# Handing merged columns out of PSUM in pieces, and reordering a chunk's steps, in a graph-network kernel

## Chip, cores and metric

One Trainium2 chip, one NeuronCore of it. The metric is the device time of one execution in microseconds (us), the lower the better.

## What is computed

100,000 nodes with 32 features and 50,000 edges, sorted by target node. Four graph layers stand one behind the other, and each adds its result to `x`; the first one applies three propagation steps:

```python
edge_index = jnp.stack([src, dst])
h = jnp.maximum(_layernorm(x, axis=-1), 0.0)
x = x + _L0_gnn_ref(h, edge_weight, src, dst, 3)   # 3 times: X = segment_sum(w * X[dst], src)
h = jnp.maximum(_layernorm(x, axis=-1), 0.0)
x = x + _L1_gnn_ref(h, edge_index, ...)            # two SAGE convolutions, sums over dst
h = jnp.maximum(_layernorm(x, axis=-1), 0.0)
x = x + _L2_gnn_ref(h, edge_attr_32, L2_gnn_eps, src, dst)
h = jnp.maximum(_layernorm(x, axis=-1), 0.0)
x = x + _L3_gnn_ref(h, edge_index, edge_weight)
```

## The kernel before, in words

Five engines run side by side and meet at semaphores only: SyncE (SP) and ScalarE (ACT) issue plain transfers, GpSimd (POOL) issues the indirect ones (gathers by index, scatters with addition), TensorE (PE), VectorE (DVE) and ScalarE compute. The edges lie on 128 partitions, 392 columns each, and are worked on in 14 chunks of 28 columns (`CC = 28`, `NCH = 14`); loops run over 7 pairs of chunks. Each engine works through its own instructions in program order.

The stages, in order:

- **x[dst]** (17 to 524 us). POOL gathers `x[dst]`, 28 indirect transfers for a chunk, into `g[0]` and `g[1]` by turns. Beside it DVE, ACT and PE look up for each edge where its `src` stands among the sorted targets (`search`, L968): DVE takes the even rows, ACT the odd ones (L590 to L596). In the midst of the search of chunk c + 1, DVE runs `take_dst(c)` (L1014): it waits for the gather, hands out the index list of the gather of chunk c + 2, copies `g` away and frees it, and only then waits for `mz_out` (L1022) and writes `mz[s]`, which SP stores (L270). Ahead of those stores SP's queue has 16 clears of 788 KB of the first sum table, each waited for (L261 to L263). ACT has no transfers in its search loop.
- **Three pushes** (591 to 2978 us), one for each propagation step. A chunk goes through these steps. DVE copies the indices (`srcst`); PE transposes them four columns at a time into `dup` (L776), and DVE compares each group of four with the indices themselves and with their neighbours' (`sel`, `selx`, L1133 and L1135, seven groups). In push 0 four more operations follow each group, which count repeated rows (`rep`, L1139 to L1145), then a layernorm (L1147, its square root on ACT), the messages `amsg` (L1148) and the target rows (`rows_of`). In pushes 1 and 2 the gathered rows are summed and scanned (`spread_rows`) and weighted (L1156). PE merges edges of one source within the 128 partitions: two matmuls for each of the 28 columns into `m2` in PSUM (L782, L785). ACT copies `m2` to `arow[s]` when all columns are there (L636), and POOL adds the 28 columns to the sum table in memory, one indirect transfer for a column (L478). An add waits for the landing of the adds two pairs of columns ahead of it (L474).
- What ties the chunks together in a push: DVE begins chunk n when ACT has copied chunk n - 1 (L1125); PE's transposes of a chunk stand behind the merges of the chunk before in its program; ACT copies chunk n when POOL is at the third column of chunk n - 1 (`arow_free`, L476); POOL begins chunk n when it is copied and its target rows are staged (L466, L467). In push 0, ACT's queue also loads two blocks of `x` for a chunk (448 KB each, L600), copies each (L606) and stores it as a node row (896 KB, L608), and SP clears the second sum table (L275), a piece for each chunk.
- At the end of a push POOL waits for its adds and gathers one row for each partition (`st2`, L488), from which DVE forms the carried `state` (`carried`, L1169); this stands ahead of all of the next push's work on DVE. SP loads the sums just made into `g` from the same moment on (L284).
- **Four rounds** (2978 to 5206 us) of gathers by POOL (L450) with the layers' arithmetic beside them, and **the last stage** (to 5752 us), in which POOL scatters rows to the output (L540).

Of the kernel before, what the change touches and what calls it, by code (L numbers as in the profile page):

```python
# [8 lines left out]
ALU = mybir.AluOpType  # L9
# [3 lines left out]
P = 128  # L13
# [33 lines left out]
SCALE = 1.0 / 32  # L47
HI = 2048.0
# [23 lines left out]
def gnn_kernel(nc, x, src, dst, ea, w, weights, out):  # L72
    with ExitStack() as ctx:
# [166 lines left out]
        def v3(ap, inner):  # L240
            return ap.rearrange("p (t f) -> p t f", f=inner)
# [7 lines left out]
        def _(sp):  # L249
# [10 lines left out]
            av = by_row[0].rearrange("(p n) f -> p (n f)", p=P)  # L260
            for k in range(CLEARS):  # L261
                sp.dma_start(av[:, k * ZW:(k + 1) * ZW], zeros).then_inc(adds_clear[0], 16)
                sp.wait_ge(adds_clear[0], 16 * (k + 1))  # L263
# [8 lines left out]
            av = by_row[1].rearrange("(p n) f -> p (n f)", p=P)  # L272
            for k in range(CLEARS):
                sp.wait_ge(amsg_ready, min(k + 1, NCH - 2))
                sp.dma_start(av[:, k * ZW:(k + 1) * ZW], zeros).then_inc(adds_clear[1], 16)  # L275

# [98 lines left out]
        def _(pool):  # L375
# [88 lines left out]
            def start_add(r, i, c):  # L464
                n = NCH * r + c
                pool.wait_ge(aidx_staged, i * 2 + (n + 1))  # L466
                pool.wait_ge(arow_ready, i * 2 + (n + 2))  # L467
                pool.nop(nofuse=True)
# [21 lines left out]
            def add(r, i, c):  # L490
                start_add(r, i, c)
                for k in range(CC):
                    add_column(r, i, c, k)
# [61 lines left out]
        def _(act):  # L555
# [32 lines left out]
            with act.Fori(0, PAIRS) as i:  # L588
                for c in range(2):
                    for k in range(1, CC, 2):  # L590
                        act.wait_ge(row_ready, i * (2 * CC) + (c * CC + k + 1))
                        act.wait_ge(row_act, i * CC + (c * (CC // 2) + k // 2 + 1))
                        row, spare = m2[:, (k % 4) * 512:(k % 4) * 512 + COLS], spare_a[k // 2 % 2]
                        nc.scalar.activation(spare[0], row, ACT.Sign, bias=above_of[c][:, k:k + 1], scale=1.0, accum_out=le[c][:, k:k + 1])
                        nc.scalar.activation(spare[1], row, ACT.Sign, bias=below_of[c][:, k:k + 1], scale=1.0,
                                             accum_out=lt[c][:, k:k + 1]).then_inc(row_act, 1)  # L596


# [11 lines left out]
            act.wait_ge(xz_0, 2)  # L610
            act.wait_ge(consts, 3)
# [8 lines left out]
            for r in range(PUSHES):  # L620
                if r == 1:
                    act.wait_ge(adds_clear[1], 16 * CLEARS)
                    act.wait_ge(zero_rows, 32 * len(sums))
                    act.wait_ge(dump_clear, 16)
                with act.Fori(0, PAIRS) as i:
                    for s in range(2):
                        n = NCH * r + s
                        if r == 0:
                            load_block(i, 2 * s)
                            load_block(i, 2 * s + 1)  # L630
# [53 lines left out]
        def _(pe):  # L684
# [83 lines left out]
            for r in range(PUSHES):  # L768
                with pe.Fori(0, PAIRS) as i:
                    for s in range(2):  # L770
                        n = NCH * r + s
                        pe.wait_ge(srcst_ready, i * 2 + (n + 1))
                        for q in range(TILES4):
                            pe.wait_ge(sel_ready, i * (2 * TILES4) + (TILES4 * n + q + 1))
                            for u in range(4):
                                ins = nc.tensor.transpose(dup[(s + q) % 2][:, u * P:(u + 1) * P],  # L776
                                                          srcst[:, 4 * q + u:4 * q + u + 1].to_broadcast([P, P]), ident[:, :])
                            ins.then_inc(dup_ready, 1)
                        pe.wait_ge(amsg_ready, i * 2 + (n + 1))
                        pe.wait_ge(arow_ready, i * 2 + (n + 1))  # L780
                        for k in range(CC):
                            nc.tensor.matmul(m2[:, k * F:(k + 1) * F], sel[:, k * P:(k + 1) * P], amsg[:, k * F:(k + 1) * F],  # L782
                                             start=True, stop=False)
                            j = k ^ 1
                            ins = nc.tensor.matmul(m2[:, k * F:(k + 1) * F], selx[:, k * P:(k + 1) * P], amsg[:, j * F:(j + 1) * F],  # L785
                                                   start=False, stop=True)
                        ins.then_inc(merged, 1)
# [21 lines left out]
        def _(dve):  # L809
# [18 lines left out]
            dve.sem_inc(arow_ready, 1)  # L828
# [292 lines left out]
            def push(r, i, c):  # L1121
# [3 lines left out]
                dve.wait_ge(arow_ready, i * 2 + (n + 1))  # L1125
# [4 lines left out]
                for q in range(TILES4):  # L1130
                    batch = TILES4 * n + q
                    dve.wait_ge(dup_ready, i * (2 * TILES4) + (batch + 1))
# [4 lines left out]
                    dve.wait_ge(sel_ready, i * (2 * TILES4) + (batch + 3))  # L1137
                    if r == 0:
# [37 lines left out]
            for r in (1, 2):  # L1176
                carried(state, r - 1)
                with dve.Fori(0, PAIRS) as i:
                    st.loop(i, 2 * per[r])
                    push(r, i, 0)  # L1180
                    push(r, i, 1)
                st.end(PAIRS, f"push {r}")
# [173 lines left out]
```

## Time and profile before

| | us |
|---|---|
| median of 3 runs | 5755.11 |
| lowest, highest | 5754.7, 5756.1 |
| the profiled execution | 5753.97 |
| its span from first to last instruction | 5752.3 |
| POOL busy | 4192.0 (73%) |
| DVE busy | 2984.0 (52%) |
| PE busy | 2250.0 (39%) |
| ACT busy | 782.4 (14%) |

All times are counted from the first instruction of the profiled execution. "Idle before" is the time in which the engine stood still just before an instruction, and what is named behind the arrow released it; "issue" means that nothing which the profile shows was waited for. An engine name with a q (SPq, ACTq) is the instruction queue that issues a transfer. A line number can be that of a helper: L875 is every scaled copy, L893 every operation that is split into halves.

### The profile page before, as it was taken

The page shows a single profiled execution, that of the slowest core. Times are in us where ns is not written, and L with a number is a line of the kernel's source. Part 1 is how long each engine was busy: PE and PEld are TensorE (multiplying, and loading weights), DVE is VectorE, ACT ScalarE, POOL GpSimd, SP SyncE. Part 2 cuts the span into 40 slices and gives each one's busy share as a digit, 9 for nine tenths or more (in the row PEclk, how much of TensorE's full clock was granted, in tenths as well). Part 3 has the DMA queues.
Part 4 walks back from the last instruction along what each step waited for, and adds up shares of the span by engine and source line. Part 5 has one row for each costly group of instructions (what it writes and reads, how often), then busy time and mean ns, then how long its engine had stood idle before and what let it go on. Part 6 is the DMA issues. An engine that isn't in the chain of part 4 may idle for free. (4 is left out here: it accounts for less than half of the span.)

```text
span 5752.3 us, 44720 instructions
## 1 busy us (share of the span) xinstructions
PE 2250.0 (39%) x10655; PEld 1866.2 (32%) x10655; DVE 2984.0 (52%) x5918; ACT 782.4 (14%) x1610; POOL 4192.0 (73%) x3563
## 2 busy tenths in 40 slices
PE   5553546453776534766602223333233322220000
PEld 3332545452765534655501222222122212210000
DVE  8776564643333313333207886555466668884331
ACT  4442000000000000000001221122122212220000
POOL 6774677776788885888887776777577767755777
PEclk8776555555555555555555556666555556555555
DMA  5111333343223222332222221111111112212110
GB/s 175 39 39 40 76 63 64 70 80 58 27 28 28 22 9 32 34 28 22 15 20 73 76 76 50 51 51 51 35 47 51 50 43 64 64 54 68 48 48 9
DMA packets 294590, 283.91 MB, mean 49 GB/s; under 512 B 214186, under 2 KB 246352, under 8 KB 294400
## 3 DMA queue, kind: packets, MB, share of 16 engines
q0 software_dynamic: 245280, 63.27, 13.8%
q1 hardware_dynamic: 41040, 174.91, 8.6%
q10 hardware_dynamic: 8192, 44.96, 2.1%
q14 instruction: 62, 0.51, 0.0%
q8 instruction: 16, 0.26, 0.0%
HBM read 155.39 MB, written 135.27 MB: 51 GB/s over the span
## 5 line engine op out<-in xcount | busy, mean ns | idle before, releaser
L478 POOL DMA_INDIRECT adds<-xs,aidxst x1176 | 1842.1, 1566 | 605.4 <-issue 474.5
L450 POOL DMA_INDIRECT g<-sums,idxst x1176 | 1171.5, 996 | 381.7 <-issue 381.7
L782 PE MATMUL m<-xs 128*128 128x32 f32 x2352 | 723.4, 401 | 466.6 <-DVEq L1157 242.1
L782 PEld LDWEIGHTS m<-xs 128*128 128x128 f32 x2352 | 640.6, 332 | 483.4 <-DVEq L1157 253.4
L785 PE MATMUL m<-xs 128*128 128x32 f32 x2352 | 722.5, 401 | 0.0
L785 PEld LDWEIGHTS m<-xs 128*128 128x128 f32 x2352 | 642.5, 333 | 0.0
L695 PE MATMUL tp<-identx,ah 128*128 128x128 f32 x784 | 178.5, 382 | 1152.7 <-DVE ah L1067 1152.6
L695 PEld LDWEIGHTS tp<-identx,ah 128*128 128x128 f32 x784 | 145.7, 208 | 1222.8 <-DVE ah L1067 1160.0
L776 PE MATMUL tp<-identx,srcst 128*128 128x128 f32 x1176 | 315.3, 431 | 572.0 <-DVE srcst L875 392.8
L540 POOL DMA_INDIRECT out_dram<-g,idxst x392 | 396.5, 1011 | 151.1 <-issue 123.7
L701 PE MATMUL m<-hid,wts 128*128 128x512 f32 x448 | 306.3, 776 | 488.4 <-ACT hid L564 488.4
L450 POOL DMA_INDIRECT g<-in_x_dram,idxst x392 | 381.1, 972 | 130.9 <-issue 130.9
L450 POOL DMA_INDIRECT g<-adds,idxst x392 | 385.3, 983 | 124.8 <-issue 124.8
L776 PEld LDWEIGHTS tp<-identx,srcst 128*128 128x128 f32 x1176 | 215.1, 218 | 661.2 <-issue 398.3
L558 ACT ACTIVATE sd<-var,lneps 128x28 f32<-128x28 f32 x154 | 48.9, 318 | 2043.1 <-DVE var L1050 2043.0
L758 PE MATMUL m<-xs 128*128 128x392 f16 x784 | 215.9, 383 | 198.3 <-DVE xs L987 111.0
L875 DVE TENSOR_SCALAR srcst<-src_i 128x28 f32 x42 | 11.2, 266 | 537.2 <-ACT xs L636 536.2
L636 ACT ACTIVATE xs<-m 128x896 f32<-128x896 f32 x42 | 38.5, 917 | 1847.6 <-PE m L785 1043.0
L710 PEld LDWEIGHTS m<-wts,hid 128*128 128x128 f32 x1568 | 251.8, 234 | 77.9 <-issue 61.3
L875 DVE TENSOR_SCALAR idxst<-gidx 128x28 int32 (+1 forms) x58 | 11.1, 193 | 492.9 <-DMA g<-sums,idxst 410.2
L701 PEld LDWEIGHTS m<-hid,wts 128*128 128x128 f32 x448 | 93.6, 260 | 509.5 <-ACT hid L564 509.4
L710 PE MATMUL m<-wts,hid 128*128 128x64 f32 (+1 forms) x1568 | 243.6, 313 | 0.0
(200 smaller groups left out, 4313.7 us busy)
## 6 DMA issues: line engine op xcount, KB each, us to landing
adds<-late SPq DMA_DIRECT2D x32, 788.0 KB, 3.7
adds<-dl ACTq DMA_DIRECT2D x28, 896.0 KB, 4.2
g<-adds SPq DMA_DIRECT2D x28, 896.0 KB, 4.6
dl<-adds SPq DMA_DIRECT2D x28, 896.0 KB, 4.6
sums<-late SPq DMA_DIRECT2D x56, 448.0 KB, 2.5
adds<-xs,aidxst POOLq DMA_INDIRECT x1176, 3.0
g<-sums,idxst POOLq DMA_INDIRECT x1176
e<-sums SPq DMA_DIRECT2D x42, 448.0 KB, 3.5
```

Source lines behind the costliest of these rows:

```text
L450: pool.indirect_dma_start(g[s][:, k * width:(k + 1) * width], None, tab, bass.IndirectOffsetOnAxis(idxst[s][:, k:k + 1], 0)).then_inc(g_fu ...
L478: pool.indirect_dma_start(adds[r][:, :], bass.IndirectOffsetOnAxis(aidxst[s][:, k:k + 1], 0), arow[s][:, k * F:(k + 1) * F], None, bounds_ ...
L540: pool.indirect_dma_start(out[:, :], bass.IndirectOffsetOnAxis(idxst[s][:, k:k + 1], 0), g[s][:, k * F:(k + 1) * F], None, bounds_check=N ...
L558: nc.scalar.activation(sd[:, :], var[:, :], ACT.Sqrt, bias=lneps[:, :], scale=1.0 / F).then_inc(sd_ready, 1)
L636: nc.scalar.activation(arow[s], m2[:, 0:W], ACT.Copy).then_inc(arow_ready, 1)
L695: ins = nc.tensor.transpose(tp[q % 2][:, u * P:(u + 1) * P], ah[:, (col[q] + u) * P:(col[q] + u + 1) * P], ident[:, :])
L701: nc.tensor.matmul(m1[q % 2][:, 0:n * P], w1b, aht[q % 2][:, 0:n * P], start=True, stop=True).then_inc(m1_ready, 1)
L710: ins = nc.tensor.matmul(m2[:, (col[q] + u) * width:(col[q] + u + 1) * width], h1t[q % 2][:, u * P:(u + 1) * P], rhs, start=True, stop=True)
L758: nc.tensor.matmul(m2[:, u * 512:u * 512 + COLS], of_e, t[:, 0:COLS], start=n == 0, stop=n == 1)
L776: ins = nc.tensor.transpose(dup[(s + q) % 2][:, u * P:(u + 1) * P], srcst[:, 4 * q + u:4 * q + u + 1].to_broadcast([P, P]), ident[:, :])
L782: nc.tensor.matmul(m2[:, k * F:(k + 1) * F], sel[:, k * P:(k + 1) * P], amsg[:, k * F:(k + 1) * F], start=True, stop=False)
L785: ins = nc.tensor.matmul(m2[:, k * F:(k + 1) * F], selx[:, k * P:(k + 1) * P], amsg[:, j * F:(j + 1) * F], start=False, stop=True)
```

## The change

Five things are done together.

1. **Pieces.** The merged columns lie in `m2` with 8 columns to a bank of 512 (`BANK = 8`, `PIECES = 4`: 8, 8, 8 and 4 columns). PE signals `merged` after each piece and waits for `arow_ready` piece by piece; ACT copies and signals each piece by itself. POOL begins the first chunk of a push with its first piece and waits again ahead of columns 8, 16 and 24; the other chunks wait for all four pieces, as before.
2. **What DVE waits for.** It begins a chunk without waiting for the copy of the chunk before, and waits instead for the merges of the chunk before, piece by piece, ahead of the comparisons that overwrite `sel`, and for the last piece ahead of `amsg`.
3. **The count of repeats in push 0** leaves the loop of comparisons and stands behind the messages.
4. **The carried state** in pushes 1 and 2 is formed in the first chunk behind its comparisons, no longer ahead of the push; the first pair of chunks is written out ahead of the loop for it.
5. **Moved transfers.** SP's 16 clears of the second sum table stand right behind the 16 of the first, ahead of the `mz` stores. ACT's loads of `x` blocks stand at the head of each chunk of its search loop, and the copies and node stores at the chunk's end.

```diff
@@ SP, ahead of the mz stores
-            av = by_row[0].rearrange("(p n) f -> p (n f)", p=P)
-            for k in range(CLEARS):
-                sp.dma_start(av[:, k * ZW:(k + 1) * ZW], zeros).then_inc(adds_clear[0], 16)
-                sp.wait_ge(adds_clear[0], 16 * (k + 1))
+            for r in range(2):
+                av = by_row[r].rearrange("(p n) f -> p (n f)", p=P)
+                for k in range(CLEARS):
+                    sp.dma_start(av[:, k * ZW:(k + 1) * ZW], zeros).then_inc(adds_clear[r], 16)
+                    sp.wait_ge(adds_clear[r], 16 * (k + 1))
@@ SP, behind the mz stores
-            for k in range(CLEARS):
-                sp.wait_ge(amsg_ready, min(k + 1, NCH - 2))
-                sp.dma_start(av[:, k * ZW:(k + 1) * ZW], zeros).then_inc(adds_clear[1], 16)
@@ POOL
-                pool.wait_ge(arow_ready, i * 2 + (n + 2))
+                pool.wait_ge(arow_ready, i * (2 * PIECES) + PIECES * (n + 1) + (1 if c == 0 else PIECES))
...
                 for k in range(CC):
+                    if c == 0 and k and k % BANK == 0:
+                        pool.wait_ge(arow_ready, PIECES * (NCH * r + 1) + k // BANK + 1)
                     add_column(r, i, c, k)
@@ ACT, search loop
             with act.Fori(0, PAIRS) as i:
                 for c in range(2):
+                    load_block(i, 2 * c)
+                    load_block(i, 2 * c + 1)
                     for k in range(1, CC, 2):
...
+                    node_block(i, 2 * c)
+                    node_block(i, 2 * c + 1)
@@ ACT, pushes
-                        act.wait_ge(merged, i * 2 + (n + 1))
                         act.wait_ge(arow_free, i * 2 + (n + 1))
-                        nc.scalar.activation(arow[s], m2[:, 0:W], ACT.Copy).then_inc(arow_ready, 1)
-                        if r == 0:
-                            node_block(i, 2 * s)
-                            node_block(i, 2 * s + 1)
+                        for p in range(PIECES):
+                            act.wait_ge(merged, i * (2 * PIECES) + (PIECES * (n + 1) + p + 1))
+                            wdt = min(BANK, CC - BANK * p) * F
+                            nc.scalar.activation(arow[s][:, p * BANK * F:p * BANK * F + wdt], m2[:, p * 512:p * 512 + wdt],
+                                                 ACT.Copy).then_inc(arow_ready, 1)
@@ PE, merges
-                        pe.wait_ge(arow_ready, i * 2 + (n + 1))
                         for k in range(CC):
-                            nc.tensor.matmul(m2[:, k * F:(k + 1) * F], sel[:, k * P:(k + 1) * P], amsg[:, k * F:(k + 1) * F],
+                            if k % BANK == 0:
+                                pe.wait_ge(arow_ready, i * (2 * PIECES) + (PIECES * n + k // BANK + 1))
+                            at = k // BANK * 512 + k % BANK * F
+                            nc.tensor.matmul(m2[:, at:at + F], sel[:, k * P:(k + 1) * P], amsg[:, k * F:(k + 1) * F],
                                              start=True, stop=False)
...
-                        ins.then_inc(merged, 1)
+                            if k % BANK == BANK - 1 or k == CC - 1:
+                                ins.then_inc(merged, 1)
@@ DVE, push
-                dve.wait_ge(arow_ready, i * 2 + (n + 1))
+                def last_merged(piece):
+                    dve.wait_ge(merged, i * (2 * PIECES) + (PIECES * n + piece + 1))
                 copy(srcst[:, :], src_i[:, of(i, c)]).then_inc(srcst_ready, 1)
...
                 for q in range(TILES4):
+                    last_merged(4 * q // BANK)
...
-                    dve.wait_ge(sel_ready, i * (2 * TILES4) + (batch + 3))
-                    if r == 0:
+                if r == 0:
+                    xn = layernorm(v3(xd[:, of(i, c, F)], F), ln_base[0], i, 2, c)
+                    last_merged(PIECES - 1)
+                    done(V.scalar_tensor_tensor(am, xn, 0.0, bc(wt[:, of(i, c)], F), ALU.max, ALU.mult))
+                    dve.sem_inc(amsg_ready, 1)
+                    dve.wait_ge(sel_ready, i * (2 * TILES4) + (TILES4 * n + TILES4 + 2))
+                    for q in range(TILES4):
                         done(V.tensor_tensor(lowsel, sel[:, 4 * q * P:4 * (q + 1) * P], low, ALU.mult))
...
-                if r == 0:
-                    xn = layernorm(v3(xd[:, of(i, c, F)], F), ln_base[0], i, 2, c)
-                    done(V.scalar_tensor_tensor(am, xn, 0.0, bc(wt[:, of(i, c)], F), ALU.max, ALU.mult))
-                    dve.sem_inc(amsg_ready, 1)
                     rows_of(i, c)
                 else:
+                    if carry_in is not None:
+                        carried(state, carry_in)
                     dve.wait_ge(g_in[s], i * 16 + 16 * (PAIRS * (r - 1) + c // 2 + 1))
...
+                    last_merged(PIECES - 1)
                     by_columns(lambda t: V.tensor_tensor(am[:, t, :], sq_tf[:, t, :], wb[:, t, :], ALU.mult))
@@ DVE, pushes 1 and 2
-                carried(state, r - 1)
-                with dve.Fori(0, PAIRS) as i:
+                push(r, 0, 0, r - 1)
+                push(r, 0, 1)
+                with dve.Fori(0, PAIRS - 1) as i:
```

## Rows read from the trace of the kernel before

**Rows 1.** Stretches: us; busy us of PE, PEld, DVE, ACT, POOL; clock; DMA; GB/s
```profile
17.50:523.40 505.90, 269.42 (x1962) 163.09 (x1962) 375.37 (x1232) 243.06 (x792) 381.09 (x392) 0.78 0.23 68
591.10:1356.90 765.80, 410.76 (x1819) 377.87 (x1817) 416.36 (x830) 46.99 (x58) 574.92 (x364) 0.50 0.38 70
1461.40:2141.20 679.80, 409.50 (x1819) 376.96 (x1817) 212.61 (x413) 22.47 (x26) 568.76 (x365) 0.50 0.29 24
```
**Rows 2.** Timeline in x[dst]: start us, us, engine, line, operation, [idle before <-releaser]
```profile
9.32 72.82 SPq L262 DMA_DIRECT2D adds<-late  x16
85.56 79.53 SPq L270 DMA_DIRECT2D adds<-late  x4
...
121.04 0.59 ACT L594 ACTIVATE xs<-m,xs 128x392 bf16<-128x392 f32 x1 [6.72 <-PE m L759]
...
198.33 0.95 POOL L450 DMA_INDIRECT g<-in_x_dram,idxst  x1 [0.31 <-issue]
...
524.85 0.63 DVE L875 TENSOR_SCALAR xd<-g 128x896 f32<-128x896 f32 x1 [18.33 <-DMA g<-in_x_dram,idxst]
```
**Rows 3.** Timeline of POOL in push 0
```profile
591.08 1.63 POOL L478 DMA_INDIRECT adds<-xs,aidxst  x1 [67.73 <-issue]
...
601.69 1.54 POOL L478 DMA_INDIRECT adds<-xs,aidxst  x1 [3.12 <-DMA adds<-xs,aidxst]
```
**Rows 4.** Timeline of all engines through one chunk of push 0
```profile
1002.63 0.18 DVE L875 TENSOR_SCALAR srcst<-src_i 128x28 f32 x1 [23.15 <-ACT xs L636]
...
1028.31 1.09 DVE L1046 TENSOR_REDUCE s<-xd 128x28 f32 x1 [0.20 <-DVE rep L1145]
...
1035.20 1.09 DVE L1148 SCALAR_TENSOR_TENSOR xs<-sq,wt 128x896 f32<-128x896 f32 x1
...
1036.40 0.64 PE L782 MATMUL m<-xs 128*128 128x32 f32 x2 [16.05 <-DVEq L1149]
...
1060.55 0.92 ACT L636 ACTIVATE xs<-m 128x896 f32<-128x896 f32 x1 [27.02 <-PE m L785]
...
1062.44 1.54 POOL L478 DMA_INDIRECT adds<-xs,aidxst  x1 [3.75 <-ACT xs L636]
```
**Rows 5.** Timeline of all engines at the start of push 1
```profile
1416.87 0.19 DVE L1171 TENSOR_TENSOR state<-st 128x32 f32<-128x32 f32 x1 [83.74 <-DMA st<-adds,idx]
...
1428.30 1.79 DVE L1102 TENSOR_TENSOR late<-g 128x224 f32<-128x224 f32 x4
...
1435.33 0.64 PE L782 MATMUL m<-xs 128*128 128x32 f32 x2 [8.65 <-DVEq L1157]
...
1459.47 0.92 ACT L636 ACTIVATE xs<-m 128x896 f32<-128x896 f32 x1 [99.22 <-PE m L785]
...
1461.39 1.56 POOL L478 DMA_INDIRECT adds<-xs,aidxst  x1 [49.57 <-ACT xs L636]
```
**Rows 6.** Timeline of DVE at the start of push 0
```profile
531.31 0.18 DVE L875 TENSOR_SCALAR srcst<-src_i 128x28 f32 x1 [0.35 <-DVE epos L1041]
...
556.95 1.09 DVE L1046 TENSOR_REDUCE s<-xd 128x28 f32 x1 [0.20 <-DVE rep L1145]
...
566.84 0.18 DVE L875 TENSOR_SCALAR aidxst<-dst_i 128x28 int32 x1
```
**Rows 7.** Landing of POOL's adds (L478) in push 0, then in push 1
```profile
DMA to landing us min/median/max: 2.9/3.1/9.2
...
DMA to landing us min/median/max: 2.9/3.0/4.9
```
**Rows 8.** Lines: ACT's copy of an `x` block; busy us, mean ns, idle before
```profile
L606 ACT ACTIVATE dl<-ah 128x896 f32<-128x896 f32 x28 | 26.5, 945 | 8.8 <-ACT dl L606 8.8
```
**Rows 9.** The `mz` line, 60 to 180 us: duration ns, first and last start
```profile
L1023 DVE TENSOR_TENSOR late<-xd,epos x4: 1092/1092/1093, 73.1 to 163.4; 128x896 f32 x3, 128x896 f32<-128x896 f32 x1
```
**Rows 10.** DMA issues of push 0: count, KB each, us to landing
```profile
adds<-dl ACTq DMA_DIRECT2D x28, 896.0 KB, 4.2
...
ah<-in_x_dram ACTq DMA_DIRECT2D x26, 448.0 KB, 6.4
```

More of the change, by code:

```diff
@@ L47 @@
 SCALE = 1.0 / 32
+BANK = 8
+PIECES = -(-CC // BANK)
 HI = 2048.0
@@ L271, in _ @@
                 sp.nop(nofuse=True)
-            av = by_row[1].rearrange("(p n) f -> p (n f)", p=P)
-            for k in range(CLEARS):
-                sp.wait_ge(amsg_ready, min(k + 1, NCH - 2))
-                sp.dma_start(av[:, k * ZW:(k + 1) * ZW], zeros).then_inc(adds_clear[1], 16)
             for r in (1, 2):
@@ L585, in _ @@
             xv = x.rearrange("(p n) f -> p (n f)", p=P)
[L588 to L596, printed above, removed]
             def load_block(i, b):
@@ L610, in _ @@
             act.wait_ge(xz_0, 2)
+            with act.Fori(0, PAIRS) as i:
+                for c in range(2):
+                    load_block(i, 2 * c)
+                    load_block(i, 2 * c + 1)
+                    for k in range(1, CC, 2):
+                        act.wait_ge(row_ready, i * (2 * CC) + (c * CC + k + 1))
+                        act.wait_ge(row_act, i * CC + (c * (CC // 2) + k // 2 + 1))
+                        row, spare = m2[:, (k % 4) * 512:(k % 4) * 512 + COLS], spare_a[k // 2 % 2]
+                        nc.scalar.activation(spare[0], row, ACT.Sign, bias=above_of[c][:, k:k + 1], scale=1.0, accum_out=le[c][:, k:k + 1])
+                        nc.scalar.activation(spare[1], row, ACT.Sign, bias=below_of[c][:, k:k + 1], scale=1.0,
+                                             accum_out=lt[c][:, k:k + 1]).then_inc(row_act, 1)
+                    node_block(i, 2 * c)
+                    node_block(i, 2 * c + 1)
             act.wait_ge(consts, 3)
@@ L628, in _ @@
                         if r == 0:
-                            load_block(i, 2 * s)
-                            load_block(i, 2 * s + 1)
                             root(ln_base[0], i, 2, s)
@@ L779, in _ @@
                         pe.wait_ge(amsg_ready, i * 2 + (n + 1))
-                        pe.wait_ge(arow_ready, i * 2 + (n + 1))
                         for k in range(CC):
-                            nc.tensor.matmul(m2[:, k * F:(k + 1) * F], sel[:, k * P:(k + 1) * P], amsg[:, k * F:(k + 1) * F],
+                            if k % BANK == 0:
+                                pe.wait_ge(arow_ready, i * (2 * PIECES) + (PIECES * n + k // BANK + 1))
+                            at = k // BANK * 512 + k % BANK * F
+                            nc.tensor.matmul(m2[:, at:at + F], sel[:, k * P:(k + 1) * P], amsg[:, k * F:(k + 1) * F],
                                              start=True, stop=False)
                             j = k ^ 1
-                            ins = nc.tensor.matmul(m2[:, k * F:(k + 1) * F], selx[:, k * P:(k + 1) * P], amsg[:, j * F:(j + 1) * F],
+                            ins = nc.tensor.matmul(m2[:, at:at + F], selx[:, k * P:(k + 1) * P], amsg[:, j * F:(j + 1) * F],
                                                    start=False, stop=True)
-                        ins.then_inc(merged, 1)
+                            if k % BANK == BANK - 1 or k == CC - 1:
+                                ins.then_inc(merged, 1)
             pe.wait_ge(weights_in, 16)
@@ L827, in _ @@
             dve.sem_inc(sel_ready, 2)
-            dve.sem_inc(arow_ready, 1)
+            dve.sem_inc(arow_ready, PIECES)
+            dve.sem_inc(merged, PIECES)
             dve.sem_inc(arow_free, 2)
@@ L1119, in _, with push @@
             dve.wait_ge(low_ready, 1)
-            def push(r, i, c):
+            def push(r, i, c, carry_in=None):
                 s, n = c % 2, NCH * r + c
                 am = v3(amsg, F)
-                dve.wait_ge(arow_ready, i * 2 + (n + 1))
+                def last_merged(piece):
+                    dve.wait_ge(merged, i * (2 * PIECES) + (PIECES * n + piece + 1))
                 copy(srcst[:, :], src_i[:, of(i, c)]).then_inc(srcst_ready, 1)
@@ L1176, in _ @@
             for r in (1, 2):
-                carried(state, r - 1)
-                with dve.Fori(0, PAIRS) as i:
+                push(r, 0, 0, r - 1)
+                push(r, 0, 1)
+                with dve.Fori(0, PAIRS - 1) as i:
                     st.loop(i, 2 * per[r])
-                    push(r, i, 0)
-                    push(r, i, 1)
-                st.end(PAIRS, f"push {r}")
+                    push(r, i, 2)
+                    push(r, i, 3)
+                st.end(PAIRS - 1, f"push {r}")
             for s in range(2):
```

## Prediction

> **What bounds the kernel now.** I read the busy times by stretch first, then POOL's timeline at the chunk borders, then one chunk across all engines, and last the two places where a push starts.
>
> In x[dst] POOL issues its 392 gathers without a pause: 505.9 us, 381 busy and the rest a gap of about 0.3 us at each [rows 1]. The search beside it is done early: after its last chunk DVE stands 18.3 us until the last gather has landed [rows 2]. So this stage lasts as long as POOL issues.
>
> In push 1 POOL again goes without a pause. From the first add of its first chunk to that of its last, 13 chunks take 679.8 us, 52.3 each [rows 1]. In push 0 the same 13 take 765.8, 58.9 each, though POOL is busy for only 6.2 us more in all of them. POOL waits there twice in a chunk: 3.7 us ahead of the first add, for ACT's copy [rows 4], and about 3 us at the fifth, for the landing of adds [rows 3]. The reader is to see that the first wait ends with a copy: POOL doesn't set the period there. What does is a ring through three engines [rows 4]: DVE starts the chunk at 1002.6, has compared and counted by 1028.3, layernorm and messages end at 1036.3, PE merges from 1036.4 to about 1060.5, ACT copies until 1061.5, POOL starts at 1062.4 and DVE takes up the next chunk. That ring is 59 us long, and the landing wait inside POOL's chunk is hidden by it.
>
> A push starts with POOL idle. Push 0's first add is at 591.1, after 67.7 us without one [rows 3]. In push 1 the add comes at 1461.4 after 49.6 us: state at 1416.9, comparisons until 1428.3, scan and weights, merges from 1435.3, copy at 1459.5 [rows 5].
>
> **Push 0, the period.** Moving the count behind the messages takes it out of the ring. From `srcst` to layernorm DVE needs 25.6 us with the count (531.3 to 556.95) [rows 6] and about 10.9 without, since in push 1 that part lies between 1417.4 (the state's end and a gap of 0.3) and 1428.3 [rows 5]. The count is thus 14.7 us, and stands beside the merges (24.1 us) [rows 4]. PE's transposes of the next chunk still come behind the merges in its program, so comparisons do not overlap them; that part of the change brings nothing by itself. The ring becomes 24.1 (merges) + 10.9 + 8.1 (layernorm, messages) = 43 us, and the copy leaves it. DVE's own work in a chunk stays 416.4 / 13 = 32 us [rows 1]. Both are under 52, so POOL becomes the bound. Its period is push 1's 52.3, plus (574.9 - 568.8) / 13 = 0.5, because single adds are longer in push 0: 52.8. I count the wait at the fifth add as gone: adds land in up to 9.2 us in push 0 and in up to 4.9 in push 1 [rows 7], and what stands only in push 0 are ACT's stores and loads and SP's clears, which leave it. 13 periods: 765.8 - 13 x 52.8 = **79 us less**. Its bounds are 52.3 (86 less) and, if 2.9 us at the fifth add stay, 55.7 (42 less).
>
> **Push 0, the start.** DVE does the same work in another order, so `aidxst` is staged at 567.0 as before [rows 6]. Messages are there 14.7 us sooner, at 550.2, and the first 8 columns are merged 8/28 x 24.1 = 6.9 us later. Their copy is of 256 columns, not 896, so under the 0.92 us of the whole one [rows 4]; I take 0.3, by the columns. That is 557.5, so the staging decides: first add at 567.0 + 1.0 (as from a copy's end to an add, 1061.5 to 1062.4) = 568, **23 us less**. Eight adds take 15 us and eight columns' merges 7, so the waits at columns 8, 16, 24 cost nothing. Chunk 1 follows: transposes at 574.3, messages at 593.3, merged at 617.4; POOL wants it at 568 + 52.8 = 620.8. It is in time by 3 us.
>
> **Pushes 1 and 2, the start.** The comparisons of the first chunk need nothing of the push before, and PE and DVE are through some 50 us before POOL ends; they leave the path: 10.9 us. POOL then starts with the first piece: 20 columns' merges (17.2) and 0.6 of the copy go. Together 28.7 us: first add at 1432.7. But chunk 1 now meets the ring. Merges of chunk 0 would end at 1424.4 + 24.1 = 1448.5, then 10.9 of transposes and comparisons, 7.0 of scan and weights (1428.3 to 1435.3) [rows 5], 24.1 of merges, 1.3 until POOL: 1491.8. POOL is ready for it at 1432.7 + 52.3 = 1485.0. A new wait of 6.8 us at the head of chunk 1, hidden today because the first add stands behind all merges. Net 21.9 a push, **44 us less** for two. From chunk 2 on the ring gains 10 us a chunk on POOL.
>
> **The moved transfers.** They cost nothing in the pushes and must be hidden in x[dst]. ACT: two copies of 0.95 [rows 8] and the issues of two stores and two loads, about 4 us a chunk, at the end of a search chunk, where ACT stands idle 6.7 us until the next chunk's first odd row [rows 2]. I cost it at zero; without that cover it would lengthen a search that has room of some 6 us a chunk (36 of gathers against 30: four `mz` lines from 73.1 to 163.4) [rows 9].
>
> SP's is the queue to watch. 16 clears and what is beside them take from 9.3 to 85.6 us [rows 2], 4.8 each, with a large copy in their first third; the second 16 stand ahead of the `mz` stores. `take_dst(2)` at about 133 waits for the first of those. I put 65 us for 16 more (bounds 57 and 76, the latter the same again) and some for ACT's stores: the store lands at about 158, and DVE stands 25 us. This hits nothing at once, because `g` is freed and the next index list given ahead of that wait. The next `take_dst` follows at 158 + 30 = 188, and the gather that needs it starts at 198.3 [rows 2]. DVE catches up 6 us a chunk and is level long before the last, where 18 us are to spare. Cost zero, with 10 us of room; for each us that the store lands after 168, a us is lost.
>
> Last, bandwidth: the Trainium skill, "DMA: Bandwidth & Descriptors", section "Issuing engines are not separate DMA queues", says that transfers of all issuing engines run on the same 16 DMA engines and interleave. The landing of adds in push 0 agrees [rows 7]; by that rule alone the moved transfers delay landings in x[dst] as they do in push 0 now, and no more.
>
> **Sum.** 79 + 23 + 44 = 146. Against the profiled execution: 5753.97 - 146 = 5608. The median of the runs is 1.1 us above it, so **5609**. Nothing behind push 2 changes.
>
> **Rivals.**
> 1. *The clears hold up the search beyond its room.* For it: 16 serial waits more on a queue whose first store is waited for; ACT's stores, 4.2 us each to landing [rows 10], come between. If they stretch three chunks' worth, the store lands at 161.8 + 4 + 17 = 183, and POOL stands 15 us once: 5624. Against: the copy that slowed the first 16 is not there again. Chance 0.17.
> 2. *The fifth add goes on waiting.* Were the late landing due to POOL's own start after a pause, 2.9 us stay in each chunk of push 0: + 38, 5647. Against: push 1's first chunk also starts after a pause and has no such wait. 0.05.
> 3. *PE goes faster.* It runs at a granted clock of 0.50 in the pushes and 0.78 in x[dst] [rows 1]. At the higher of its levels (2.4 against 1.2 GHz) merges take half: the wait of 6.8 goes and first pieces come 3.4 sooner, 20 us for two pushes: 5589. For it: work follows more closely at the starts. Against: 60% busy in push 1 and still 0.50. 0.03.
> 4. *Slower: transfers and gathers share x[dst] one after the other.* The moved ones, counted singly, are 28 stores of 4.2, 14 pairs of loads of 6.4 and 16 clears of 4.8 us, 284 us in all [rows 2, 10]. If none of it could run beside the gathers, x[dst] would last 284 us longer: 5609 + 284 = 5893. It decides from half of that, 146 us, on. Against: the first two chunks' gathers ran beside 16 clears, and POOL issued without a pause; DMA engines are 23% busy in the stage [rows 1]. 0.04.
> 5. *The pieces and the early comparisons do nothing* (another wait keeps DVE or POOL at the whole chunk): only the period and the start of push 0 remain, 44 less of a gain: 5653. 0.04.
>
> **How the numbers follow.** Forecast 0.67, rivals 0.17, 0.05, 0.03, 0.04, 0.04. The forecast's own bounds: period 52.3 (- 6), no wait at chunk 1 (- 14), so 5589; upward, some us in x[dst] and a period of 53.5 (+ 10), so 5622. With rival 1 up to a store that lands at 195 (+ 27) the range is 5589 to 5640; rivals 2, 4 and 5 are left out (0.13). What a measurement here can tell from no change is 0.2%, 11.5 us. All cases but rival 4 are faster by more: faster 0.95, slower 0.04, same 0.01.
>
> **What would show it.** In the profile after: first add of push 0 at 568, its period 52.8, no wait at the fifth add; in push 1 the first add some 21 us after the state gather was issued, a wait of 6 to 7 us at the second chunk and none later; a long DVE wait ahead of the third `mz` line, and POOL's gathers still ending near 523. Wrong would be: waits of POOL for ACT's copies past chunk 1, a pause between gathers, or search rows waiting for ACT at chunk borders.

## The result, and the profile after

| | before | after |
|---|---|---|
| median of the runs, us | 5754.9 (4 runs) | 5628.4 (4 runs) |
| ratio, 95% interval | | 0.9772 (0.9758 to 0.9785) |
| both kernels once more (experiment 1), us | 5753.0 | 5615.8, ratio 0.9765 (0.9749 to 0.9781) |
| the profiled execution, us | 5753.97 | 5615.07 |

One of the four executions behind the median of 5628 was disturbed and took 6507 us; the ratio leaves it out.

The forecast was 5609 with a range of 5589 to 5640, and 5608 for the profiled execution. The stretches of [rows 1], over the same work in the changed kernel (x[dst], then the first 13 chunks of pushes 0 and 1; stretch, its us, busy us of PE, PEld, DVE, ACT, POOL, granted clock, DMA share, GB/s):

```profile
17.10:528.90 511.80, 266.12 (x1962) 160.80 (x1962) 375.22 (x1233) 267.81 (x820) 379.37 (x392) 0.79 0.48 166
572.70:1265.90 693.20, 423.75 (x1879) 389.18 (x1878) 421.74 (x847) 28.94 (x74) 582.19 (x365) 0.50 0.24 9
1341.50:2026.40 684.90, 431.41 (x1922) 397.44 (x1921) 214.79 (x430) 28.43 (x69) 567.19 (x364) 0.50 0.29 24
```

In push 0 the 13 chunks last 693 us, not 766: POOL's waits are gone, though it is busy for 582 us where it was 575. x[dst] lasts 5.9 us longer and its DMA engines are busy 48% of the time, not 23%. Push 1 is 5 us longer behind its first add. Here are POOL's chunk borders on its timeline, which answer to [rows 3], [rows 4] and [rows 5] (start us, us, operation, idle before):

```profile
203.07 1.46 POOL L449 DMA_INDIRECT g<-in_x_dram,idxst  x1 [5.39 <-DVEq L1029]
...
572.70 1.63 POOL L477 DMA_INDIRECT adds<-xs,aidxst  x1 [43.84 <-DVE aidxst L883]
...
580.21 1.54 POOL L477 DMA_INDIRECT adds<-xs,aidxst  x1 [0.30 <-issue]
...
947.32 1.54 POOL L477 DMA_INDIRECT adds<-xs,aidxst  x1 [0.30 <-issue]
...
1319.66 1.03 POOL L487 DMA_INDIRECT st<-adds,idx  x1 [2.38 <-issue]
1341.52 1.56 POOL L477 DMA_INDIRECT adds<-xs,aidxst  x1 [20.83 <-ACT xs L642]
...
1399.61 1.54 POOL L477 DMA_INDIRECT adds<-xs,aidxst  x1 [6.43 <-issue]
```

Seven readings, from the top: a pause between two gathers of x[dst] that was not there; the first add of push 0, released by the staging of its rows; its fifth add, with no wait for landings; a chunk of push 0 that begins 0.30 us behind the last add of the chunk before, where 3.6 stood; the state gather; the first add of push 1, 20.8 us behind it where 49.6 stood; and a new wait of 6.4 us at that push's second chunk.

From these points, and the same ones in push 2, the gain of the profiled execution is accounted for. First add of push 0: 591.1 to 572.7, 18.4 less. Its 13 periods: 72.6 less. From the last chunk of push 0 to the first add of push 1: 104.5 to 75.6, 28.9 less, and into push 2 29.1 less. Inside push 1 5.1 more, inside push 2 6.0 more. Together 137.9 of the 138.8 us between the two spans; behind push 2 nothing changed that matters.

The start of push 1 on DVE and ACT shows why, against [rows 5]:

```profile
1326.01 0.19 DVE L1188 TENSOR_TENSOR state<-st 128x32 f32<-128x32 f32 x1 [99.44 <-DMA st<-adds,idx]
1326.24 1.80 DVE L1110 TENSOR_TENSOR late<-g 128x224 f32<-128x224 f32 x4
...
1330.93 1.95 DVE L1173 TENSOR_TENSOR xs<-sq,wt 128x224 f32<-128x224 f32 x4 [0.15 <-DVE state L1115]
...
1340.13 0.38 ACT L642 ACTIVATE xs<-m 128x256 f32<-128x256 f32 x1 [122.68 <-PE m L791]
```

The sum over rows (L1110) follows the state at once; the comparisons stood between them before. The first copy is one of 256 columns, 0.38 us, and comes 7.2 us after the messages, not 24.

In x[dst] SP's queue and the third `mz` line answer to [rows 2]:

```profile
8.95 149.44 SPq L266 DMA_DIRECT2D adds<-late  x32
161.91 42.34 SPq L274 DMA_DIRECT2D adds<-late  x4
...
165.62 1.09 DVE L1031 TENSOR_TENSOR late<-xd,epos 128x896 f32 x1 [34.71 <-DMA adds<-late]
...
530.41 0.63 DVE L883 TENSOR_SCALAR xd<-g 128x896 f32<-128x896 f32 x1 [19.13 <-DMA g<-in_x_dram,idxst]
```

The 32 clears end 76 us later than the 16 did, the first `mz` store goes out at 161.9, and DVE stands 34.7 us for it. Before the last gather DVE still stands 19.1 us: the search caught up, but the 5.4 us that POOL paused are not caught up, since POOL is the bound of the stage.

A second delay stands between that store and POOL's pause. DVE hands out the next index list at 201.6, which is 35.9 us behind the third `mz` line, and 7.4 of them are a pause where its loop goes on to the next pair of chunks. With ACT's transfers back in push 0 (experiment 4) the same pause is 3.3 us, and in the kernel before it is 3.3 as well; here is the changed kernel and then that of experiment 4:

```profile
190.54 0.75 DVE L982 TENSOR_SCALAR xs<-tp,floor 128x512 f16<-128x512 f32 x1 [7.41 <-issue]
```
```profile
167.97 0.75 DVE L983 TENSOR_SCALAR xs<-tp,floor 128x512 f16<-128x512 f32 x1 [3.28 <-issue]
```

In the profiles taken of experiments 1, 2, 3, 5 and 9, which all have ACT's transfers beside the search, the pause is 6.5 to 7.2 us. The profile names nothing that ends it, so its cause stays open.

### The profile page after: what moved, and what is told of

It is laid out like the page before. It is cut to its first block and busy times, and to the rows that moved or that the text cites. A ratio compares the mean times of both kernels' runs of the same rounds, so it can differ in the third digit from the quotient of the medians.

```text
span 5613.5 us, 44910 instructions
## 1 busy us (share of the span) xinstructions
PE 2239.8 (40%) x10655; PEld 1861.4 (33%) x10655; DVE 2965.2 (53%) x5918; ACT 795.7 (14%) x1736; POOL 4196.1 (75%) x3563
## 5 line engine op out<-in xcount | busy, mean ns | idle before, releaser
L1146 DVE TENSOR_TENSOR xs<-tp,srcst 128x512 f32<-128x512 f32 x294 | 202.1, 687 | 287.3 <-PE tp L780 285.0
L642 ACT ACTIVATE xs<-m 128x256 f32<-128x256 f32 (+1 forms) x168 | 51.4, 360 | 1923.5 <-POOLq L474 1269.1
```

The lines of the kernel that those rows point to most:

```text
L642: nc.scalar.activation(arow[s][:, p * BANK * F:p * BANK * F + wdt], m2[:, p * 512:p * 512 + wdt], ACT.Copy).then_inc(arow_ready, 1)
L1146: V.tensor_tensor(v3(sel[:, 4 * q * P:4 * (q + 1) * P], P), v3(dup[(s + q) % 2][:, :], P), bc(srcst[:, 4 * q:4 * q + 4], P), ALU.is_equal)
```

## Experiments

Two theories stood against each other on three questions: what shortened the period of push 0 (the count moved behind the messages, or the moved transfers), what made x[dst] longer (the order in SP's queue, or bandwidth), and what the starts of the pushes gain from which part.

### 1. The changed kernel again

No edit.

> The changed kernel once more. Its four first times lay at 5615 to 5630 us apart from one disturbed run, while the kernel before kept within 4 us. Theory: the spread comes from x[dst], where DVE stands until the first mz store behind 32 clears has landed (34.7 us in the profile, POOL 5.4 us late): times between 5612 and 5632, and in the profile a longer run shows a longer wait ahead of the third mz line, with the gap between two gathers longer by the same. Rival: the spread is the drift of another stage: then x[dst] ends near 529 in any profile, and another stage is longer.

Measured: 5614.7 to 5621.9, median 5615.8, profile with a pause of 4.4 us between the gathers and a DVE wait of 34.8. Here the times of the changed kernel lie no further apart (7.3 us) than those of the kernel before (6.9). The profile taken here was of the shortest run, so no long run was looked into, and kernels without the wait behave both ways (experiments 2 and 3). What made the longer times of the first runs was not found.

### 2. Clears back in push 0

```diff
-            for r in range(2):
+            for r in range(1):
...
+            for k in range(CLEARS):
+                sp.wait_ge(amsg_ready, min(k + 1, NCH - 2))
+                sp.dma_start(av[:, k * ZW:(k + 1) * ZW], zeros).then_inc(adds_clear[1], 16)
```

> The changed kernel with the second table's clears back behind the mz stores, one for each chunk of push 0. Theory: the 5.4 us that POOL loses between two gathers in x[dst] go, DVE's 34.7 us wait goes, first add of push 0 at 567; the clears in push 0 land beside adds whose waits have slack: about 5609, and a spread of a few us. Rival: a clear delays the adds of its chunk and POOL, now the bound in push 0, waits about 3 us in each of 14 chunks: 5650.

Measured: 5613.6 (5612.9 to 5614.5). POOL's pause in x[dst] is gone, the gathers end at 521, the first add of push 0 is at 565.0, which is 7.7 us sooner. In push 0 one wait stands against that:

```profile
1077.76 1.59 POOL L481 DMA_INDIRECT adds<-xs,aidxst  x1 [4.27 <-DMA adds<-xs,aidxst]
```

No other add of push 0 waits more than 1 us for a landing: a single clear beside a chunk's adds costs no wait, and only where the last clears go out in a bunch do landings come 4.3 us late, once. Moving the clears was worth nothing that the runs show: the medians are 5613.6 without and 5615.8 with it.

### 3. One clear behind each `mz` store

```diff
-            for r in range(2):
+            for r in range(1):
...
                     sp.dma_start(edge_rows[2][:, ...], mz[s]).then_inc(mz_out[s], 16)
+                    sp.dma_start(av1[:, bass.ds(i * (2 * ZW) + s * ZW, ZW)], zeros).then_inc(adds_clear[1], 16)
```

> The changed kernel with one clear of the second table behind each mz store in x[dst], the last two behind the loop. Theory: no clear stands ahead of an mz store that is waited for, so DVE's long wait and POOL's 5.4 us go while push 0 stays free of transfers: 5609, spread of a few us. Rival (bandwidth, not the order in SP's queue, makes x[dst] longer): 5615 or more, gathers of the stage end at 529 as in the changed kernel.

Measured: 5611.6 (5608.3 to 5619.1); no pause between gathers, they end at 522.4. Nearly the same bytes move in the same stage (164 GB/s over it, where the changed kernel has 166), so the pause came from the order in SP's queue and not from a lack of bandwidth for the gathers. The spread of 11 us stayed, against the expectation.

### 4. ACT's loads, copies and stores back in push 0

```diff
-                    load_block(i, 2 * c)
-                    load_block(i, 2 * c + 1)
...
-                    node_block(i, 2 * c)
-                    node_block(i, 2 * c + 1)
... in the pushes, for r == 0
+                            load_block(i, 2 * s)
+                            load_block(i, 2 * s + 1)
...
+                            node_block(i, 2 * s)
+                            node_block(i, 2 * s + 1)
```

> The changed kernel with ACT's x loads, copies and node stores back in push 0. Theory: POOL sets the period of push 0 now, so the wait at the fifth add (about 3 us, hidden before by the ring) comes back and is paid: 53.3 to 56 us a chunk, about 40 us in 14 chunks, less some 5 us in x[dst] where the clears land sooner: 5650. Rival (the landing wait came from POOL's pause, not from the stores): period stays at 53.3, total about 5610.

Measured: 5641.6 (5639.1 to 5643.0), 26 above the changed kernel where 35 were expected. A wait for landings is back in each of the 13 chunks, from the fourth on at the seventh add and not the fifth. ACT's copy now waits for POOL to reach the third column of the chunk before it, and the stores behind the copy go out some 2 and 4 us after that (853.5 and 855.1, in a chunk that POOL began at 849.9); in the kernel before, the copy came ahead of POOL's first add:

```profile
863.92 1.60 POOL L477 DMA_INDIRECT adds<-xs,aidxst  x1 [3.27 <-DMA adds<-xs,aidxst]
```

The period is 55.6 where it was 53.3. What had been hidden in the kernel before is paid once POOL sets the pace. And without ACT's transfers beside them the 32 clears were through sooner: the first `mz` store goes out at 143.9, 58 us later than in the kernel before and not 76, DVE stood 17.0 us for it, not 34.7, and POOL had no pause. It takes both, clears and ACT's transfers, to use up the search's room.

### 5. Only the moves, in the kernel before

The diff's parts for SP and for ACT's loops, and nothing else.

> The kernel before with only the transfers moved: all 32 clears ahead of the mz stores, ACT's loads, copies and node stores in its search loop. Theory: push 0 stays bound by its ring of DVE, PE and ACT, 59 us a chunk, since the wait at the fifth add was hidden in it; ACT's queue is clear but it was no part of the ring. x[dst] gets the 5 us of the changed kernel. So no gain: 5753 + 5 = 5758, the period of push 0 at 58.9. Rival (the moved transfers carry the gain of push 0): 5700 or less, period near 53.

Measured: 5756.4, ratio 1.0008 (0.9998 to 1.0018): no gain, and 5 us more that the interval does not tell from none. In push 0 the wait at the fifth add went and came back at the chunk's first:

```profile
203.55 1.45 POOL L447 DMA_INDIRECT g<-in_x_dram,idxst  x1 [6.55 <-DVEq L1018]
...
1009.47 1.54 POOL L475 DMA_INDIRECT adds<-xs,aidxst  x1 [6.13 <-ACT xs L636]
```

6.1 us where 3.6 and 2.9 stood; the period stays at 58.9. This is the ring of [rows 4], shown by taking away what was hidden in it. POOL pauses before every chunk here and no landing wait follows, which is also against rival 2.

### 6. Only the order and the pieces

Experiments 2 and 4 together: both kinds of transfers in push 0.

> The changed kernel with both kinds of transfers back in push 0: the new order of the steps and the pieces alone. Theory: x[dst] ends at 523 as before, first add of push 0 at 567, 24 sooner; the period of push 0 is POOL's 53.3 plus the wait of about 3 us for landings that ACT's stores cost when nothing hides it (55.6 where only they were put back), and one more such wait of 4 us where SP's clears bunch up; pushes 1 and 2 start as in the changed kernel. 5642 + 3 = 5645. With the moves alone at 5756 (before: 5752) the two parts do not add: - 107 and + 4 alone, - 137 together. Rival (the parts add): 5611.

Measured: 5645.8 (5644.4 to 5648.3), ratio 0.9816. With experiment 5 the table is complete: order and pieces alone give 106 us, moves alone give nothing (5 us more, within the interval), both give 137. The moves are worth 30 us, and only with the rest.

### 7. The count of repeats back between the comparisons

```diff
-                    dve.wait_ge(sel_ready, i * (2 * TILES4) + (TILES4 * n + TILES4 + 2))
-                    for q in range(TILES4):
-                        done(V.tensor_tensor(lowsel, ...
...
                     V.tensor_tensor(v3(selx..., ALU.is_equal).then_inc(sel_ready, 1)
+                    dve.wait_ge(sel_ready, i * (2 * TILES4) + (batch + 3))
+                    if r == 0:
+                        done(V.tensor_tensor(lowsel, ...
```

> The changed kernel with the count of repeats back between the comparisons of push 0, all else as changed. Theory: the ring of push 0 is 24.1 + 25.6 + 8.1 = 57.8 us again, longer than POOL's 53.3, so the period goes to 58 and POOL waits some 5 us a chunk for ACT's copy: 13 x 4.6 = 60 more and the first add up to 5 later: 5675 to 5680. Rival (not the count but the early start and the pieces shorten the ring): period stays below 55, 5640 or less.

Measured: 5703.6 (5699.7 to 5707.6): 88 above the changed kernel. The period is the expected ring, 57.9, with 5.6 us of waiting in each chunk. I had expected 5675 to 5680. The first add came 9.7 us later and not up to 5, though 2.5 of them are a longer pause in x[dst]. The rest of what I missed stands at the second chunk:

```profile
582.37 1.63 POOL L477 DMA_INDIRECT adds<-xs,aidxst  x1 [50.69 <-issue]
...
657.00 1.54 POOL L477 DMA_INDIRECT adds<-xs,aidxst  x1 [22.21 <-ACT xs L642]
...
1004.25 1.54 POOL L477 DMA_INDIRECT adds<-xs,aidxst  x1 [5.56 <-ACT xs L642]
```

With the first piece handed out early, the second chunk starts from 16 us less of a lead, and all of that comes back as a wait: 22.2, of which 5.6 is that of every chunk. The gain of an early first add lasts only where the ring is shorter than POOL's chunk. Moving the count is what does this in push 0.

### 8. POOL waits for all pieces in the first chunk

```diff
-                pool.wait_ge(arow_ready, i * (2 * PIECES) + PIECES * (n + 1) + (1 if c == 0 else PIECES))
+                pool.wait_ge(arow_ready, i * (2 * PIECES) + PIECES * (n + 1) + PIECES)
```

> The changed kernel, but POOL waits for all four pieces in the first chunk of a push as in the others. Theory: first adds of pushes 1 and 2 come 17 us later, and the 6.4 us wait at the second chunk goes, so + 11 each; in push 0 the merges end 8 us behind the staging of the rows, so + 8 there: 5615 + 30 = 5645. Rival (the wait at the second chunk is of another source and stays): 5658.

Measured: 5647.4 (5642.0 to 5650.6), 32 above.

```profile
1364.81 1.56 POOL L477 DMA_INDIRECT adds<-xs,aidxst  x1 [37.73 <-ACT xs L640]
...
1417.37 1.54 POOL L477 DMA_INDIRECT adds<-xs,aidxst  x1 [0.30 <-issue]
```

The first add of push 1 comes 37.7 us behind the state gather, 16.9 later, and the wait at the second chunk is gone. In push 0 the first add is at 579.2, 6.5 later, of which 2.3 are a longer pause in x[dst].

### 9. The carried state ahead of the push

```diff
-                push(r, 0, 0, r - 1)
+                carried(state, r - 1)
+                push(r, 0, 0)
```

> The changed kernel with the carried state formed ahead of a push's first chunk, as before. Theory: transposes and comparisons of the first chunk of pushes 1 and 2 wait again for the state, so each first add comes 10.9 us later (31.7 us after the state gather in place of 20.8); the ring from that add to the second chunk is unchanged, its wait stays at 6.4: 5615 + 22 = 5637. Rival (g's load, not the comparisons, is last at the start): below 5620.

Measured: 5640.2 (5633.0 to 5644.3), 24 above. The first add is 31.3 us behind the state gather, 10.5 more, and the wait at the second chunk stays:

```profile
207.00 1.45 POOL L449 DMA_INDIRECT g<-in_x_dram,idxst  x1 [11.92 <-DVEq L1029]
...
1356.76 1.56 POOL L477 DMA_INDIRECT adds<-xs,aidxst  x1 [31.29 <-ACT xs L642]
...
1414.86 1.54 POOL L477 DMA_INDIRECT adds<-xs,aidxst  x1 [6.43 <-issue]
```

The profile taken here also has the longest pause in x[dst] of all, 11.9 us, behind a DVE wait of 40.3.

### 10. No count of repeats

The count of push 0 is left out and `rep` set to one, so all rows of that push go to spare rows.

```diff
-                        done(V.tensor_tensor(lowsel, ...
-                        done(V.tensor_reduce(rep..., v3(lowsel, P), ...
...
+            done(V.memset(rep[:, :], 1.0))
```

> The changed kernel without the count of repeated rows in push 0 (its result is set to one, so all rows of that push go to spare rows); the rest runs. Theory: single adds are longer while DVE works on tiles in SBUF (adds of push 0: 44.9 us busy a chunk with the count beside them, 43.2 in the last two chunks where DVE is done): the period of push 0 falls from 53.3 to about 52.4, 12 us in 13 chunks; the first add comes with the first piece, 9 us sooner, and 6 of them return as a wait at the second chunk, since the ring of 43 us now starts with the add: 5615 - 12 - 3 = 5600. Rival (adds of push 0 are longer for another reason, their targets or the memory): the period stays at 53.3, 5612.

Measured: 5603.3 (5597.3 to 5606.4), 12 below. The first add is at 562.8 and a wait of 6.7 us stands at the second chunk. Ten chunks of push 0 behind that, of this kernel and then of the changed one, as stretches:

```profile
673.50:1196.90 523.40, 339.80 (x1512) 314.80 (x1512) 186.55 (x376) 21.83 (x56) 437.94 (x281) 0.50 0.24 9
```
```profile
679.90:1214.10 534.20, 339.57 (x1512) 314.60 (x1512) 333.17 (x676) 21.28 (x55) 448.86 (x280) 0.50 0.24 9
```

DVE is busy 187 us in place of 333, the adds take 437.9 in place of 448.9, and the ten chunks 523.4 in place of 534.2. The 11 us are the adds' own time. The rival (targets or memory) isn't excluded by this run by itself, since the adds' targets changed too; but in the changed kernel itself the last two chunks of push 0, with DVE nearly idle, take 86.4 / 2 = 43.2 us of adds each against 44.9 in the ten chunks ahead. Adds of one kernel and one push settle it. In those ten chunks 81 adds run with nothing on DVE beside them and last 1.54 us, 1.56 at most. 42 run beside comparisons alone (L1146, L1148), which read PSUM: the same. 77 run beside the operations of the count alone (L1157 to L1163), which work from SBUF to SBUF: 1.68 us in the mean, up to 1.79.

### 11. The scan beside the merges: a version below both kernels

Experiment 3, and in pushes 1 and 2 the scan of every chunk but the first ahead of its comparisons; ACT spreads the scan's mask a chunk earlier.

```diff
+                def take_rows():
+                    dve.wait_ge(g_in[s], ...)
+                    spread_rows(g[s][:, :], state, i, c, ...)
+                    dve.sem_inc(g_free, 1)
+                if r and carry_in is None:
+                    take_rows()
                 for q in range(TILES4):
                     batch = TILES4 * n + q
                     last_merged(4 * q // BANK)
... ACT, chunk c of a push
-                            spread(s, i)
+                        spread(c + 1, i)
```

> The kernel with one clear behind each mz store, and in pushes 1 and 2 the scan of every chunk but the first ahead of its comparisons, beside the merges of the chunk before; ACT spreads the mask of a chunk one chunk earlier for it. Theory: the wait of 6.4 us at the second chunk is a ring of merges 24.1, comparisons 10.9, scan and weights 7.0; with 5.0 of scan out of it 1.4 us are left: 10 us less in two pushes, 5611 - 10 = 5601. Rival (comparisons were already waiting on something else, for example PE's transposes): the wait stays at 6 us and the time at 5611.

Measured: 5597.3 (5592.9 to 5602.3), ratio to the kernel before 0.9735 (0.9719 to 0.9751); 14 us below experiment 3, which was measured at another time, 10 of them expected. The other 4 are no more than these kernels' times lie apart.

```profile
1386.35 1.54 POOL L481 DMA_INDIRECT adds<-xs,aidxst  x1 [1.55 <-issue]
...
2141.28 1.54 POOL L481 DMA_INDIRECT adds<-xs,aidxst  x1 [1.21 <-issue]
```

The waits at the second chunk are 1.6 and 1.2 us where 1.4 were worked out.

## Why the prediction was right, point by point

- **The bound of push 0.** Right, and shown: a ring of merges, comparisons with the count, layernorm and messages. Experiment 5 kept the ring and got nothing, experiment 7 put the count back and got a period of 57.9 where the sum of its parts was 57.8. So all the rest of the new order and the pieces took 1.0 us off the 58.9, about the copy that leaves the ring, and the count the remainder.
- **The period after.** 53.3, not 52.8: the term of 0.5 us for longer adds was sized by the push 0 of before, where POOL was busy 574.9 us in 13 chunks; it is busy 582.2 now, against 568.8 in push 1, and the term is 1.0 (53.3 against 52.3). That more adds fall beside DVE's work once POOL has no pauses is the likely reason. Over 13 chunks that is 6 of the 79 us.
- **The wait at the fifth add.** Right that it goes with ACT's stores; experiment 4 has it back. Rival 2 fell, by experiment 5 too.
- **The start of push 0.** The staging of rows releases the first add, as worked out, at 572.7 and not 568: x[dst] ends 5.5 us later, and DVE's work in between was 0.8 shorter than before.
- **Starts of pushes 1 and 2.** 28.9 and 29.1 less where 28.7 stood, and a new wait of 6.4 and 6.1 where 6.8 stood. Experiment 8 shows the pieces' share (16.9 a push, 10.5 of it net, as the wait goes), experiment 9 the comparisons' (10.5), experiment 11 that the new wait is the ring of merges, comparisons and scan (the profile itself names no releaser for it).
- **The moved transfers.** This step failed in its sizes: cost zero, by a store that lands at about 158 and a next index list 30 us behind it. The store landed at 165.6. Sixteen more clears took 76 us, the upper bound, not 65: ACT's transfers run beside them, and without those (experiment 4) it was 58 and DVE stood 17 us, not 35. By the prediction's own rule, a us lost for each that the store lands after 168, a landing at 165.6 should still have been free. It cost 5.4 us, because the index list came 35.9 us behind it. The room was thus 28 to 30 us of DVE wait, not 35: 34.7 of wait gave a pause of 5.4, 36.6 gave 6.5, 40.3 gave 11.9, and 17.0 none. Rival 1, the same mechanism, was priced at 15 us and holds with 4 to 12. The order in SP's queue is its cause, by experiment 3.
- **ACT at the chunk borders.** Costed at zero, and this was wrong for the one chunk that mattered. DVE's pause at the turn of its loop is 7.4 us where ACT's transfers stand in the search, and 3.3 where they don't (the kernel before and experiment 4). Those 4.1 us lie between the late store and the index list that POOL waited for, so with the shorter pause some 1.3 of the 5.4 us would be left (an estimate: 5.4 - 4.1). Elsewhere in the stage they are covered: DVE caught up all of its 35 us before the last gather.
- **Rival 3** (a faster PE) fell: the granted clock stayed at 0.50 in the pushes. **Rival 4** (transfers and gathers one after the other) fell: POOL was busy as before in x[dst] (379 us against 381) with DMA engines at 48%. By the Trainium skill, "DMA: Bandwidth & Descriptors", section "Issuing engines are not separate DMA queues", transfers of all issuing engines run on the same DMA engines and interleave. The trace agrees, as the 51 MB moved into the stage (16 x 788 KB, 28 x 896 KB, 28 x 448 KB) lengthened it by 5.9 us, 5.4 of them one wait. **Rival 5** fell by experiments 8 and 9.
- **The sum.** 137.9 of gain in the profile against 146: 6.4 are missing in the period, 4.6 at the start of push 0, where x[dst] ends later, and pushes 1 and 2 gave 3 more than forecast (46.9 against 44). So the profiled time, 7 us above its forecast of 5608, comes of misses of 11 us one way, and of 3 the other way with 1 behind push 2. The median of the first runs, 5628, lies another 13 us above the profiled run, and nothing here explains those; in those of experiment 1 they were 1.

## What to carry to other kernels

Where an engine waits, look for the ring that closes over the others and add up its parts; only an operation taken out of that ring shortens the period, and waits of the bound engine that the ring hides are paid in full once the ring is short, so the two edits have to be judged together (here + 5, which may be nothing, and - 106 alone, - 137 together). A first result handed on early is kept only if the ring is shorter than the consumer's step, and even then the second step has to be checked. Before transfers are moved into a stage, look at what stands behind them in their queue and who waits for it: the same transfers, issued behind the stores that were waited for, cost nothing that the runs show (experiment 3). Where such transfers use up a stage's room in one stretch, every us that they add in that stretch is paid, whatever room the stage has in the mean.

## What the runs showed of the hardware

POOL's indirect adds take longer beside some of DVE's operations. Their shortest and usual time is 1.54 us. In ten chunks of push 0 of the changed kernel they last 1.68 us in the mean beside the count's operations, which work from SBUF to SBUF, and 1.54 beside comparisons that read PSUM or beside nothing (experiment 10). It isn't every operation on SBUF: four adds beside the last product of the layernorm and its reciprocal took 1.54 as well. For a chunk of 28 that makes 44.9 us busy, with DVE nearly idle 43.2, and with the count left out 437.9 / 10 = 43.8. The Trainium skill, "SBUF — State Buffer", section "SBUF: two separate sides", says that VectorE and GpSimd have a pair of SBUF ports in common, which one of them holds for a whole instruction beside certain operations of VectorE. That may be the cause, but no run here tests it; the effect seen is 1 to 2 us in 53.

The landing of a POOL add is 3.0 to 3.1 us in the median of pushes 0 and 1, before and after. The longest was 9.2 us in push 0 of the kernel before, with ACT's stores of 896 KB beside it [rows 7], 7.8 with them back (experiment 4), and 4.0 in push 0 of the changed kernel:

```profile
DMA to landing us min/median/max: 2.9/3.1/4.0
```
